# The adjacency matrix laid out in memory chunk by chunk

### Which function is being tuned?

```python
def _L0_gnn_ref(input, A, h0, y):            # N = 5000, F = 128, C = 16 classes, y one-hot
    adj = A * (y @ y.T)                      # keep the edges within a class
    row_l1 = jnp.maximum(jnp.sum(jnp.abs(adj), axis=1, keepdims=True), 1e-12)
    adj = adj / row_l1
    return (1.0 - 0.1) * (adj @ input) + 0.1 * h0

h = jnp.maximum(_layernorm(x, axis=-1), 0.0)
x = x + _L0_gnn_ref(h, adj, L0_gnn_h0, L0_gnn_y)
```

### What does the change do?

Before the launch the host writes the whole blocks of the matrix a second time, as three arrays, one for each group. Each has the shape (chunks, 128, two block widths), the last dimension padded to a multiple of 64 floats: 3840, 3648 and 2560. A chunk's load then reads, for each partition, both blocks as one contiguous run of 15,360, 14,400 or 10,240 bytes, and writes it to the same place in `a_ring`. The last chunk of a group has one block. `adj_t` stays as an input, for the remainder rows and the general path. Waits, order of the loads, number of bytes loaded and all that the engines compute are as before.

```diff
-def build_masked_adjacency(nc, x, adj_t, rem, h0, y, y_t, y_tiles, out, *, N):
+def build_masked_adjacency(nc, x, adj_t, rem, h0, y, y_t, y_tiles, adj_a, adj_b, adj_c, out, *, N):
...
+        adj_of = (adj_a, adj_b, adj_c)
...
             for g, c in every:
                 q = place[g, c]
-                bs, w, before = blocks_of(c), WIDTH[g], held_by(q)
+                before = held_by(q)
...
-                j, i = bs[0] * P, FIRST[g] * P
-                sp.dma_start(a_of(q), adj_t[j:j + len(bs) * P, i:i + w].rearrange("(b p) i -> p b i", p=P),
-                             ).then_inc(a_loaded[g][c % SLOTS[g]], 16)
+                at, end = region(q)
+                sp.dma_start(a_ring[:, at:end], adj_of[g][c, :, 0:end - at]).then_inc(a_loaded[g][c % SLOTS[g]], 16)
...
+    def in_chunks(g):
+        at, end = columns_of(g, n, p)
+        w = end - at
+        chunks = np.zeros((-(-full // (2 * p)), p, -(-2 * w // 64) * 64), adj.dtype)
+        for b in range(full // p):
+            chunks[b // 2, :, b % 2 * w:(b % 2 + 1) * w] = adj_t[b * p:(b + 1) * p, at:end]
+        return chunks
```

More of the change, by code:

```diff
@@ L803 @@
         "y_tiles": y_tiles,
+        "adj_a": in_chunks(0),
+        "adj_b": in_chunks(1),
+        "adj_c": in_chunks(2),
     }
```

### What did one profiled run look like?

One profiled execution on the slowest core, in us unless ns is written; L12 is line 12 of the kernel. 1 busy time (PEld: TensorE's weight loads), 2 busy tenths in 40 slices (PEclk: granted clock), 3 DMA queues, 4 the chain that ended last, 5 costly groups with the idle time before them and its releaser, 6 DMA issues.

```text
span 281.1 us, 10028 instructions
## 1 busy us (share of the span) xinstructions
PE 238.6 (85%) x4553; PEld 229.2 (82%) x4553; DVE 250.1 (89%) x244; ACT 229.2 (82%) x217; POOL 196.5 (70%) x100
## 2 busy tenths in 40 slices
PE   4162899989998968979999699999887999998891
PEld 1072899979997968979999699989887999988791
DVE  4989999999997899899877599999798999997985
ACT  5693899989975768788696499998998996987890
POOL 1186899999996765599999786366166894745440
PEclk9757599999999997999999989999979999999996
DMA  7999999999999999999999999999999999999702
GB/s 239 422 401 398 421 419 416 420 354 419 418 417 416 419 418 418 417 417 420 418 414 423 419 415 416 418 417 417 413 401 415 411 414 417 412 413 412 295 31 93
DMA packets 18281, 109.30 MB, mean 389 GB/s; under 512 B 1320, under 2 KB 1400, under 8 KB 18240
## 3 DMA queue, kind: packets, MB, share of 16 engines
q1 hardware_dynamic: 17248, 103.97, 90.7%
q10 hardware_dynamic: 576, 2.62, 2.3%
q0 software_dynamic: 416, 2.09, 1.9%
HBM read 105.93 MB, written 2.62 MB: 386 GB/s over the span
## 4 chain that ended last, share of the span: by engine, by line
DMA 45%; PE 22%; DVE 15%; POOL 8%; issue 7%; ACT 1%; SPq 1%; DVEq 0%; POOLq 0%; ACTq 0%
DMA a_ring<-adj_t 40%; PE ps L499 9%; DVE m_ring L655 9%; PE ps L501 9%; POOL neg L355 7%; DMA x_sb<-x 6%; PE ps L533 3%; DVE stats L623 2%; ACT junk L437 1%; DVE out_sb L700 1%; DVE out_sb L694 1%; POOL h_sb L326 0%; PE ps L523 0%; DVE recip L687 0%; SPq L270 0%
## 5 line engine op out<-in xcount | busy, mean ns | idle before, releaser
L655 DVE SCALAR_TENSOR_TENSOR m_ring<-ps,label_col,a_ring 128x1920 bf16<-128x1920 uint8 (+3 forms) x118 | 221.4, 1933 | 19.8 <-DMA a_ring<-adj_t 18.0
L499 PE MATMUL ps<-h_sb,m_ring 128*128 128x129 f16 x1560 | 197.1, 224 | 30.5 <-DVE m_ring L655 17.2
L437 ACT ACTIVATE junk<-a_ring 128x3840 uint8<-128x3840 uint16 (+5 forms) x60 | 174.2, 2912 | 32.2 <-DMA a_ring<-adj_t 32.2
L501 PE MATMUL ps<-h_sb,m_ring 128*128 128x128 f16 x1560 | 196.8, 226 | 0.0
L355 POOL TENSOR_SCALAR neg<-a_ring 128x3840 bf16<-128x3840 f32 (+2 forms) x50 | 148.9, 2987 | 59.8 <-DMA a_ring<-adj_t 59.7
L499 PEld LDWEIGHTS ps<-h_sb,m_ring 128*128 128x128 bf16 x1560 | 156.4, 101 | 35.6 <-DVE m_ring L655 23.0
L501 PEld LDWEIGHTS ps<-h_sb,m_ring 128*128 128x128 bf16 x1560 | 155.0, 99 | 0.0
L533 PE MATMUL ps<-h_sb,neg 128*128 128x1 f16 x1340 | 40.6, 163 | 2.3 <-POOL neg L355 2.3
L533 PEld LDWEIGHTS ps<-h_sb,neg 128*128 128x128 bf16 x1340 | 38.5, 96 | 3.3 <-POOL neg L355 3.0
L446 ACT ACTIVATE junk<-a_ring 128x3600 uint8<-128x3600 f32 (+4 forms) x10 | 24.4, 2444 | 0.0
L413 ACT ACTIVATE h_full<-x_sb,shift,rstd 128x128 f32<-128x128 f32 x40 | 15.8, 480 | 2.6 <-DVE shift L644 2.6
(11 more groups left out here) (69 smaller groups left out, 58.9 us busy)
## 6 DMA issues: line engine op xcount, KB each, us to landing
a_ring<-adj_t SPq DMA_DIRECT2D x19, 1920.0 KB, 17.4
a_ring<-adj_t SPq DMA_DIRECT2D x19, 1800.0 KB, 18.5
a_ring<-adj_t SPq DMA_DIRECT2D x19, 1280.0 KB, 17.9
x_sb<-x SPq DMA_DIRECT2D x4, 640.0 KB, 16.0
h_full<-h ACTq DMA_DIRECT2D x4, 640.0 KB, 9.6
result<-out_sb POOLq DMA_DIRECT2D x2, 960.0 KB, 10.8
a_ring<-adj_t SPq DMA_DIRECT2D x1, 960.0 KB, 18.2
a_ring<-adj_t SPq DMA_DIRECT2D x1, 900.0 KB, 15.8
```

Source lines behind the costliest of these rows:

```text
L437: nc.scalar.activation(junk[k % 2][:, 0:nb * w].rearrange("p (b i) -> p b i", i=w), a_of(q).bitcast(U16)[:, :, 0:2 * w:2], ACT.Copy, accum ...
L499: nc.tensor.matmul(acc(k, 0, W1), m, h_sb[:, b, 0:W1], start=(b == 0 and k % PER_BANK == 0), stop=False, skip_group_check=True)
L501: mm = nc.tensor.matmul(acc(k, 0, F), m, h_sb[:, b, W1:W], start=False, stop=(b == NB - 1), skip_group_check=True)
L655: nc.vector.scalar_tensor_tensor(m_ring[:, at % MR, i:i + w], label_row[g][:, i:i + w], label_col[:, b:b + 1], a_of(q)[:, b % 2, i:i + w], ...
```

### How long did it take before?

| | us |
|---|---|
| median of 3 runs | 282.96 (282.9 to 283.05) |
| the profiled execution | 282.9 |
| its span in the trace | 281.1 |
| VectorE busy | 250.1 (89%) |
| TensorE matmul busy | 238.6 (85%) |
| ScalarE busy | 229.2 (82%) |
| GpSimd busy | 196.5 (70%) |

### What did the forecast say?

The prediction took DMA bandwidth to bound the kernel: 7296 fewer runs x 7 ns / 16 engines is 3.2 us, lowered to 2.4 us, giving 280.6 us, with a range of 277.8 to 283.3 us.

### What happened to the run time?

Faster: a run takes 1.4% less time than it did.

| | before | after |
|---|---|---|
| median, us | 282.93 (282.63 to 283.05, 4 runs) | 278.65 (278.46 to 279.41, 4 runs) |
| ratio, 95% interval | 1 | 0.9855 (0.9835 to 0.9875) |
| the profiled execution, us | 282.9 | 279.41 |
| its span, us | 281.1 | 277.5 |
| VectorE busy, us | 250.1 | 249.8 |

The kernel is faster by 4.3 us, 1.5%. The profiled execution after the change is the slowest of its four, so the two traces show only 3.5 us of it.

A forecast was written before the change was run, and what follows sets the result against it.

The forecast's parts named there:

- DMA bandwidth bounds the kernel: In both long windows the DMA engines are fully busy at 420 and 415 GB/s; bandwidth, not latency, sets the pace.
- what the stream saves comes off the end nearly one for one: The end of the chain of waits goes load to load, so time saved on loads should shorten the kernel almost equally.
- A fixed price for a run, independent of its length: On each contiguous run of the matrix loads, about 7 ns of a DMA engine that does not scale with bytes.
- The price, put at 7 ns from two windows of one trace: Runs of 7680 bytes at 292.6 ns and 5120 bytes at 197.4 ns leave about 7 ns not scaling with bytes.
- the sum of 3.2 us cut to 2.4 us for caution: 57 loads lose 7296 runs; at 7 ns over 16 engines 3.2 us, lowered to 2.4 us as rates differ 1.2%.
- VectorE and TensorE, busy for over 19 of 20 us late in the kernel, might keep part of the gain: In the later window, VectorE busy 19.16 and TensorE 19.68 of 20 us may lose part of the gain; no size given.
- The way to the other side: Adjacent 15 KB runs spread worse, stream loses 1% of roughly 255 us: 285.5 us; slower by over 0.2%: chance 0.13.

### Why was the prediction right, and its size short?

The main cause is the number of contiguous runs that the loads consist of. The change halves the runs of 57 loads, 7296 fewer, and each run costs one of 16 DMA engines about 9 ns besides its bytes. The kernel took 278.65 us in place of 282.93 us. With the runs cut in two again, but each chunk still laid out in one place, the kernel took 282.89 us, as before the change. With long runs spread over as much memory as before it took 278.74 us, against 278.63 us for the changed kernel. Nearness in memory, the other half of the change, is worth nothing measurable here.

- **DMA bandwidth bounds the kernel, and what the stream saves comes off the end nearly one for one: right.** The last load landed 3.6 us earlier and the span became 3.6 us shorter, with the same 12.6 us behind it. VectorE did the same work (250.1 and 249.8 us busy), and its idle time before the masking fell from 19.8 to 16.2 us.
- **A fixed price for a run, independent of its length: right.** Halving the runs once (from two for each partition to one) gave 9.3 ns for each run, and doubling them (from two to four, 291.16 us) cost 8.9 ns for each. The 291.4 us expected for the latter came from 9 ns a run. The intervals, about 8 to 11.5 and 7.8 to 9.6 ns, overlap, so the price is the same within them for runs of 2.5 to 15 KB.
- **The price, put at 7 ns from two windows of one trace, and the sum of 3.2 us cut to 2.4 us for caution: both too small.** This is the step that failed: a run measured about 9 ns, and the saving 4.3 us. The 7 ns are what is left when two rates that differ by 1.2% are set against each other: 3 x the time of a 5120-byte run less 2 x that of a 7680-byte run, 3 x 197.4 - 2 x 292.6 ns. The rates of other windows of the kernel before, shown below, spread by at least 2 GB/s with the same run length (420 and 418 with long runs, 415 and 413 with short ones), and with other pairs of these the same formula gives anything from 4 to 10 ns. Two more windows lie further off: 395 GB/s from 50 to 70 us, where a small load from another queue ran as well, and 410 GB/s from 190 to 210 us, where the second group ends and the third begins. So 9 ns was within what the trace allowed, and that the estimate came as near as 7 ns is partly luck in the two windows taken. Cutting the sum by a quarter assumed an error in one direction only, and it went in the other. The median of 278.65 us lies inside the range of 277.8 to 283.3 us, 1.95 us under the 280.6 us forecast.
- **VectorE and TensorE, busy for over 19 of 20 us late in the kernel, might keep part of the gain: no sign of it.** The share of the DMA engines is still full, 1.01 from 30 to 250 us. Had readers held the faster stream back, a run would have been worth less there than in the slower streams. It was worth 9.3 ns from two runs to one and 8.9 ns from four to two, though the intervals would hide a small loss.
- **The way to the other side, long runs close together spreading worse over the memory or the engines and costing 1%: refuted.** Long runs near (278.63 us) and spread (278.74 us) took the same time, both 4 us under the kernel before.

The four windows of the kernel before that the bullet on the price speaks of (start:end, length, engines' busy us with instructions, TensorE clock, DMA share, GB/s):

```profile
50.00:70.00 20.00, 18.64 (x392) 18.46 (x390) 19.80 (x10) 18.64 (x21) 19.53 (x10) 1.00 1.02 395
70.00:90.00 20.00, 18.66 (x408) 18.40 (x405) 17.19 (x9) 16.16 (x9) 18.41 (x7) 1.00 1.01 418
...
190.00:210.00 20.00, 17.92 (x321) 17.24 (x319) 17.58 (x10) 18.67 (x15) 9.55 (x4) 0.91 1.01 410
210.00:230.00 20.00, 18.32 (x390) 17.95 (x387) 18.99 (x22) 18.53 (x23) 16.34 (x8) 1.00 1.02 413
```

On the price of a run the Trainium skill has a figure: "DMA: Bandwidth & Descriptors", section "Why small descriptors are slow (HBM only)", gives a fixed overhead of about 3 cycles for each packet, and 32 bytes of metadata for each descriptor. With 32 bytes for each cycle and the fabric clock of 850 MHz, both from the Trainium skill's section "Where 436 GB/s comes from" that would be 4 cycles or 4.7 ns, an estimate from the page, and 2.1 us for this change. The runs here measured about 9 ns for each contiguous run and a gain of 4.3 us, about twice that, so for a kernel whose DMA engines never rest the measurement decides.

The Trainium skill's section "Where 436 GB/s comes from" also says that the memory side binds such loads at about 358 GB/s for a core, and works this out as half of the rate of a memory stack that two cores share. This kernel runs on one core and reads at 421 GB/s for 220 us, so that limit did not bind it.

What stays open is what in a run takes the 9 ns: the step to another place in the source, or the packet itself. In each kernel the number of packets changed together with the number of runs in the source, while in `a_ring` the bytes of a partition lie end to end in all of them.

### What carries over to other kernels?

Where the DMA engines are fully busy from start to end, count the contiguous runs, not only the bytes. Here runs removed x about 9 ns / 16 engines was the saving, even with runs of several KB. The 9 ns are worked out from the kernel's own time, so they hold for a kernel that waits for its loads as this one does. How far apart the runs lay made no difference between one chunk in a row and a chunk spread over 5.2 MB. A price that is the difference of two nearly equal rates has a wide error on both sides, so widen the range for it and leave the middle where the sum puts it.

### What did the runs show of the hardware?

With four runs for each partition the load instruction itself became slow on its queue. In the third group of columns one issue took a median of 3062 ns, against 328 ns with one run, 368 ns in the kernel before and 540 ns with two runs in chunks laid out one after another. The view is of SyncE's load instructions in the kernel with four runs (min/median/max ns, first and last start us):

```profile
L274 SPq DMA_DIRECT2D a_ring<-adj_c x20: 539/3062/6326, 197.6 to 262.9; - x20
```

and in the changed kernel:

```profile
L273 SPq DMA_DIRECT2D a_ring<-adj_c x20: 327/328/372, 190.3 to 249.7; - x20
```

In that group seven loads fit into the ring, so 7 x 512 runs can be outstanding. In the first two groups of the same kernel it is 5 x 512, and the medians are 613 and 540 ns. A limit on what can be outstanding would explain this, but no kernel varied that number alone, so the cause is not shown. Single issues of 4.6 us occur in the first group of the kernel before too. The slow issues need not have cost time: the share of the DMA engines was full meanwhile, and the price for each run, 8.9 ns, came out no higher than from two runs to one, 9.3 ns, where the median issue stays under 0.6 us.
